# A VectorE subtraction moved ahead of a rank step and two maxima in the first stage of a graph-transformer kernel

## The chip, the cores and the metric

The kernel runs on one core of a Trainium2 chip. The metric is device time in microseconds (us) of one execution. Engine names: PE is TensorE, DVE is VectorE, ACT is ScalarE, POOL is GpSimd, SP is SyncE. Each engine runs its own instruction stream in order; semaphores tie the streams together.

## The reference

The input is 8192 nodes of 512 features and 131072 edges. The parts that matter here, cut short (`mm` is a matrix product):

```
xn = layernorm(x)
h = mm(xn, weight.T)                          # "graph projection"; summed over the edges:
gnn = segment_sum(edge_weight * h[dst], src)
z = layernorm(xn) * g1 + be1
q, k, v = split(mm(z, Wqkv) + bqkv)           # 8 heads of 64
k_prime = exp(k @ Pmat - rowmax(k @ Pmat))    # 256 features a head
kv = k_prime.T @ v ; k_sum = sum(k_prime)     # over all 8192 nodes
...                                           # attention, MLP, residuals: second stage
out = x + ffn(layernorm(x + gnn + mix))       # third stage
```

## The kernel before

Three stages follow one another. The change touches the first, `a_chunk`, which runs 16 times (one time before a loop, two a pass in the loop, one time behind it), each time on 512 nodes held as 4 tiles of 128. Numbers are kept as two f16 halves (high and low), and a product is three matmuls (high x high, high x low, low x high).

In one chunk PE computes q (4 products), k (4), v (4), and then for each of 4 pairs of heads, h = 0 to 3:

- features e(4h) to e(4h+3), one for each tile (L1496, twelve short matmuls for two of them at a time);
- the graph projection g(h) of tile h (L1426, twelve matmuls of 512 columns);
- from h = 1 on, the product kv(h-1) of the exponentials with v (L1520), and for h = 1 and 2 eight transposes for the next chunk (L1487).

Beside that stand 16 rank steps a chunk (L1507 and L1509, two matmuls each), part of a counting sort of the edges by destination. Rank steps 8 to 15 (`RANK_E`) stand ahead of and behind each g(h).

The results land in four PSUM banks, used in turn in a fixed order, `MM_A`: q0 to q3, k0 to k3, v0 to v3, then e0 e1 e2 e3 g0, e4 e5 e6 e7 g1, and so on. Before PE writes into a bank it waits for whoever reads the result four places earlier in that order (`a_bank`, `e_banks`, `a_wait`):

```
elif name == "g":
    pe.wait_ge(ga_lo, j * NT + (k + 1))
else:
    pe.wait_ge(exp_made, j * MS + (k + 1))
```

So e(4h+2) and e(4h+3), which PE does as one step, wait for the exponential of e(4h-1) and for `ga_lo` of g(h-1); and g(h) waits for the exponential of e(4h).

Who empties the banks: for each e, DVE takes the row maxima (`maxima`, L1099), then ACT the exponential in two halves (L721). For each g, ACT writes the high half (L728, semaphore `ga_hi`), then DVE the low half: `g_low` (L1077) reads the bank and the high half and sets `ga_lo`. For each rank step DVE reduces the rank bank (L1042, `rank_free`) and builds the one-hot tile of the step after next (L1033). DVE also adds kv into its sum (`kv_add`, L1062) and makes the low half of the transposes (`zt_low_a`, L1050), two of each for h = 2 and 3. ACT does its exponentials and the high halves in the order of `MM_A`.

After a chunk's 16 rank steps DVE works out 64 columns of addresses (L1125, `addr_made`), and POOL scatters the edges by 64 indirect transfers (L632). The second stage's first chunk does not need the sorted edges; the ones after it do.

Of the kernel before, what the change touches and what calls it, by code (L numbers as in the profile page):

```python
# [141 lines left out]
def build(nc, x, src, dst, ew, wgT, wqkv, bqkv, pmat, wproj, bproj, w1, b1, w2, b2, g1, be1, g2, be2,  # L142
# [15 lines left out]
    with ExitStack() as ctx:  # L158
# [168 lines left out]
        def hold(eng, s, value):  # L327

            eng.wait_ge(s, value)
            eng.sem_inc(idle, 1)  # L330
# [5 lines left out]
        def mm_a(i, key):  # L336
            return i * len(MM_A) + (MM_A[key] + 1)
# [517 lines left out]
        def _(dve):  # L855
# [3 lines left out]
            def link(ins):  # L859

                ch.step(ins)
                hold(dve, dve_done, ch.value())

            def settle():
                hold(dve, dve_done, ch.value())
# [126 lines left out]
            def norm_stats(i):  # L992

                hold(dve, x_loaded, i * 16 + 16)
                for t in range(NT):
                    last = vec.bn_stats(stats[:, t, :], xz[:, t, :])
                link(last)
                for t in range(NT):
                    last = vec.bn_aggr(mv[:, t, :], stats[:, t, :])
                link(last)  # L1000

            def norm_root(i):


                if not (isinstance(i, int) and i == 0):
                    hold(dve, z_made, i * NT)
                link(vec.tensor_scalar(nv[:, 0, :], mv[:, :, 1], EPS, None, ALU.add))
                link(vec.scalar_tensor_tensor(nv[:, 1, :], nv[:, 0, :], EPS, mv[:, :, 1], ALU.mult, ALU.add))
                link(vec.tensor_scalar(ng[:, :, :], nv[:, :, :].bitcast(I32), 1, None, ALU.logical_shift_right))
                link(vec.tensor_scalar(nr[:, :, :].bitcast(I32), ng[:, :, :], -1.0, float(0x5F3759DF),  # L1010
                                       ALU.mult, ALU.add))
                for _ in range(3):
                    link(vec.scalar_tensor_tensor(nh[:, :, :], nr[:, :, :], -0.5, nr[:, :, :], ALU.mult, ALU.mult))
                    link(vec.tensor_tensor(nh[:, :, :], nh[:, :, :], nv[:, :, :], ALU.mult))
                    link(vec.scalar_tensor_tensor(nr[:, :, :], nh[:, :, :], 1.5, nr[:, :, :], ALU.add, ALU.mult))

            def norm_put(i, par):

                if not (isinstance(i, int) and i == 0):
                    hold(dve, xn_stored, i * 16)  # L1020
                for t in range(NT):
                    last = vec.tensor_scalar(xn[:, t, :], xz[:, t, :], mv[:, t, 0:1], nr[:, 0, t:t + 1],
                                             ALU.subtract, ALU.mult)
                last.then_inc(xn_made, 1)
                link(vec.tensor_tensor(nh[:, 0, :], nr[:, 0, :], nr[:, 1, :], ALU.mult))
                vec.scalar_tensor_tensor(invs[:, par, :], nh[:, 0, :], 1.0 / WS, nv[:, 1, :], ALU.mult, ALU.mult)
                hold(dve, xn_made, i + 1)
                vec.scalar_tensor_tensor(shift[:, :], mv[:, :, 0], -1.0, nr[:, 1, :], ALU.mult, ALU.mult)\
                    .then_inc(z_ready, 1)
                hold(dve, z_ready, i + 1)  # L1030

            def rank_onehot(i, r):
                vec.tensor_tensor(  # L1033
                    onehot[:, r % 2, :, :],
                    bucket[:, bass.ds(i * CCOLS + r * SORT_COLS, SORT_COLS)].unsqueeze(1)
                    .broadcast_to([P, BLOCKS, SORT_COLS]), block_ids[:, :, :], ALU.is_equal)\
                    .then_inc(onehot_made, 1)

            def rank(i, r):

                hold(dve, rank_full, i * SORT_STEPS + (r + 1))
                vec.tensor_reduce(pos[:, r * SORT_COLS:(r + 1) * SORT_COLS],  # L1042
                                  ps[:, RANK_BANK, :].rearrange("p (b c) -> p c b", c=SORT_COLS), X, ALU.max)\
                    .then_inc(rank_free, 1)
                if r + 2 < SORT_STEPS:
                    rank_onehot(i, r + 2)

            def zt_low_a(i, par, k):
                hold(dve, za_hi, i * KB + (k + 1))
                vec.tensor_tensor(zT[par][:, 1, k, :], ps[:, TR0 + k % 2, :], zT[par][:, 0, k, :], ALU.subtract)\  # L1050
                    .then_inc(za_lo, 1)
# [6 lines left out]
            def kv_add(i, h):  # L1058
                hold(dve, kv_full, i * PAIRS + (h + 1))
                to = kv[:, 2 * h:2 * h + 2, :, :].rearrange("p h c e -> p (h c e)")  # L1060

                vec.scalar_tensor_tensor(to, ps[:, KV_BANK, 0:4 * VW], 1.0 / float(NF) ** 0.5, to,  # L1062
                                         ALU.mult, ALU.add).then_inc(kv_free, 1)

            def a_chunk(i, par, last=False):
                settle()
                rank_onehot(i, 0)
                rank_onehot(i, 1)

                def qk_low(u, to, j):  # L1070
                    hold(dve, qk_hi, i * 8 + (u + 1))
                    vec.tensor_tensor(to[:, 1, j, :], tmp[:, u % MMB, :], to[:, 0, j, :], ALU.subtract)\
                        .then_inc(qk_lo, 1)

                def g_low(h):
                    hold(dve, ga_hi, i * NT + (h + 1))
                    vec.scalar_tensor_tensor(hb[:, h, 1, :], mm_bank(MM_A["g", h]), invs[:, par, h:h + 1],  # L1077
                                             hb[:, h, 0, :], ALU.mult, ALU.subtract).then_inc(ga_lo, 1)
                for j in range(4):
                    qk_low(j, qT, j)  # L1080
                    if j in RANK_Q:
                        rank(i, RANK_Q[j])
                if not last:
                    norm_stats(i + 1)
                for j in range(4):
                    qk_low(4 + j, kT, j)
                    if j in RANK_K:
                        rank(i, RANK_K[j])
                    if j == 1 and not last:
                        norm_root(i + 1)  # L1090
                if not last:
                    norm_put(i + 1, 1 - par)
                for r in RANK_V:
                    rank(i, r)

                def maxima(h, t):
                    m = NT * h + t
                    hold(dve, mm_full, mm_a(i, ("e", m)))
                    vec.tensor_reduce(nmax[:, m, :], mm_bank(MM_A["e", m]).rearrange("p (e f) -> p e f", e=2),  # L1099
                                      X, ALU.max, negate=True).then_inc(max_made, 1)  # L1100
                for h in range(PAIRS):
                    if h:
                        rank(i, RANK_E[h - 1][1])
                    maxima(h, 0)
                    maxima(h, 1)
                    if h:
                        g_low(h - 1)
                    if h >= 2:
                        kv_add(i, h - 2)
                        if not last:  # L1110
                            zt_low_a(i + 1, 1 - par, 2 * h - 4)
                            zt_low_a(i + 1, 1 - par, 2 * h - 3)
                    maxima(h, 2)
                    maxima(h, 3)
                    rank(i, RANK_E[h][0])
                rank(i, RANK_E[PAIRS - 1][1])
                g_low(PAIRS - 1)
                kv_add(i, PAIRS - 2)
                hold(dve, rank_free, i * SORT_STEPS + (SORT_STEPS + 1))
                link(vec.tensor_scalar(posi, pos, -OWN, RANK_UNIT, ALU.add, ALU.mult))  # L1120
                vec.tensor_scalar(posl, posi, P - 1, None, ALU.bitwise_and)
                link(vec.tensor_scalar(post, posi, 7, None, ALU.logical_shift_right))
                link(vec.tensor_scalar(pos, post, -2.0, float(2 * TILES - 1), ALU.mult, ALU.add))
                link(vec.scalar_tensor_tensor(pos, post, 2.0, pos, ALU.mult, ALU.min))
                vec.scalar_tensor_tensor(addr[:, bass.ds(i * CCOLS, CCOLS)], posl, float(TILES), pos,  # L1125
                                         ALU.mult, ALU.add).then_inc(addr_made, 1)
                hold(dve, addr_made, i + 1)
                kv_add(i, PAIRS - 1)
                hold(dve, kv_free, i * PAIRS + (PAIRS + 1))
# [676 lines left out]
```

## Time and profile before

| what | value |
|---|---|
| time, median of 3 runs | 4277.62 us |
| lowest and highest of the runs | 4265.6 and 4284.99 us |
| the profiled execution, its own time | 4277.52 us |
| its span, first to last instruction | 4275.5 us |
| mean granted TensorE clock over the span | 0.928 |

The profile is one execution taken by the hardware profiler. A granted clock of 1.00 is 2.4 GHz, 0.50 is 1.2 GHz; a value between is a mean over a stretch that holds both. In a timeline, one line is a run of like instructions: start, time from the first start to the last end, engine, line of the kernel, operation, result and operands, count, and in brackets the idle time ahead of it and what ended it. Neighbouring instructions of an engine overlap a little, so a step is best read from start to start.

### The profile page before, as it was taken

To read this page: it belongs to the slowest core of one execution; us is meant where nothing else is said; L and a number is where in the kernel's file an instruction comes from. 1 tells how busy PE (TensorE), PEld (TensorE's weight loads), DVE (VectorE), ACT (ScalarE), POOL (GpSimd) and SP (SyncE) were. 2 spreads that over 40 slices of the span, in tenths; PEclk is the share of its full clock that TensorE was granted. 3 is DMA by queue.
4 is the path that set the end of the run, shared out by engine and by line. 5 is a ranking of instruction groups with operands and counts; after the bars stand their busy time and mean duration, and the time that the engine had idled before them with its cause. 6 is when DMAs were issued, how large, how long until landed. Compare 5 with 4: busy or idle time off the path is not lost.

```text
span 4275.5 us, 84211 instructions
## 1 busy us (share of the span) xinstructions
PE 3724.2 (87%) x21046; PEld 1903.5 (45%) x21046; DVE 2559.6 (60%) x6189; ACT 1438.0 (34%) x2670; POOL 2216.3 (52%) x2217
## 2 busy tenths in 40 slices
PE   6398888889998888788889888988898888888999
PEld 2144444454444444444444444434444444444455
DVE  5645444444545444466676667666766766676576
ACT  0233333333333333322323232323232323233586
POOL 1116666656666666655555555555555556452000
PEclk9689899888989888899999999999999999999999
DMA  2211111111111110256665656656665666563454
GB/s 77 84 51 49 44 42 42 51 52 42 51 42 51 42 42 22 85 175 188 179 197 170 192 181 190 184 186 181 182 185 174 198 180 192 174 196 113 152 188 148
DMA packets 244533, 531.85 MB, mean 124 GB/s; under 512 B 78420, under 2 KB 78548, under 8 KB 239512
## 3 DMA queue, kind: packets, MB, share of 16 engines
q0 software_dynamic: 124928, 303.70, 24.8%
q1 hardware_dynamic: 110616, 205.18, 14.0%
q10 hardware_dynamic: 8448, 16.78, 1.0%
q8 instruction: 215, 3.52, 0.3%
q14 instruction: 326, 2.67, 0.2%
HBM read 420.83 MB, written 104.66 MB: 123 GB/s over the span
## 4 chain that ended last, share of the span: by engine, by line
PE 61%; DVE 14%; issue 13%; ACT 4%; DMA 3%; DVEq 3%; POOL 1%; SPq 0%; ACTq 0%; POOLq 0%
PE ps L1426 36%; PE ps L1520 6%; PE ps L1608 4%; PE ps L1694 3%; PE ps L1758 2%; DMA arena<-h_d,slots 2%; PE ps L1496 2%; PE ps L1509 2%; DVE arena L1154 1%; PE ps L1443 1%; PE ps L1507 1%; PE ps L1702 1%; POOL arena L640 1%; DVEq L1154 1%; DVE arena L1279 1%
## 5 line engine op out<-in xcount | busy, mean ns | idle before, releaser
L640 POOL DMA_INDIRECT arena<-h_d,slots x1152 | 1173.6, 1019 | 952.3 <-PE ps L1608 658.4
L632 POOL DMA_INDIRECT slots_d<-edge x1024 | 1001.8, 978 | 640.2 <-issue 331.2
L1608 PE MATMUL ps<-arena 128*64 128x512 f16 x3456 | 500.6, 400 | 95.6 <-DVE arena L1154 56.2
L1165 DVE SCALAR_TENSOR_TENSOR arena<-arena,keep,ps 128x512 f32<-128x512 f32 x576 | 427.1, 742 | 219.2 <-PE ps L1608 149.1
L752 ACT ACTIVATE arena<-ps,nmax 128x256 f32<-128x256 f32 x512 | 214.9, 471 | 728.9 <-DVE nmax L1263 728.9
L1426 PE MATMUL ps<-arena 128*128 128x512 f16 x1536 | 401.1, 421 | 14.4 <-ACT arena L721 12.9
L1426 PE MATMUL ps<-arena,w_s 128*128 128x512 f16 x1536 | 349.6, 386 | 26.6 <-DVE arena L1317 26.6
L1154 DVE SCALAR_TENSOR_TENSOR arena<-lane_ids,slots 128x128 f16<-128x128 f32 x1156 | 351.9, 345 | 0.2 <-DVE slots L1329 0.2
L1042 DVE TENSOR_REDUCE slots<-ps 128x4 f32<-128x512 f32 x256 | 175.6, 686 | 289.5 <-PE ps L1509 284.6
L1426 PE MATMUL ps<-w_s,arena 128*128 128x512 f16 x1536 | 342.4, 380 | 1.2 <-DVE arena L1317 1.2
L1694 PE MATMUL ps<-kv,arena 128*128 128x65 f32 x2048 | 276.7, 279 | 54.7 <-DVE arena L1256 54.3
L1608 PEld LDWEIGHTS ps<-arena 128*64 128x64 f16 x3456 | 153.6, 111 | 360.2 <-issue 179.4
L1694 PEld LDWEIGHTS ps<-kv,arena 128*128 128x128 f32 x2048 | 252.5, 194 | 109.0 <-issue 99.2
L1520 PE MATMUL ps<-arena 128*128 128x65 f32 x2048 | 278.6, 301 | 11.7 <-DVE kv L1062 11.7
L1520 PEld LDWEIGHTS ps<-arena 128*128 128x128 f32 x2048 | 269.5, 216 | 24.9 <-issue 24.9
L1426 PEld LDWEIGHTS ps<-arena 128*128 128x128 f16 x1536 | 156.6, 107 | 239.4 <-issue 93.4
L1099 DVE TENSOR_REDUCE nmax<-ps 128x2 f32<-128x512 f32 x256 | 162.9, 682 | 163.9 <-PE ps L1496 162.9
L721 ACT ACTIVATE arena<-ps,nmax 128x256 f32<-128x256 f32 x512 | 198.9, 476 | 161.1 <-DVE nmax L1099 161.1
L1317 DVE TENSOR_TENSOR arena<-arena 128x512 f16<-128x512 f32 x192 | 132.1, 690 | 201.9 <-ACT arena L744 200.5
L1426 PEld LDWEIGHTS ps<-arena,w_s 128*128 128x128 f16 x1536 | 147.5, 99 | 225.1 <-DVE arena L1317 34.2
L1263 DVE TENSOR_REDUCE nmax<-ps 128x2 f32<-128x512 f32 x256 | 174.6, 682 | 99.5 <-PE ps L1426 91.2
L1426 PEld LDWEIGHTS ps<-w_s,arena 128*128 128x128 f16 x1536 | 149.3, 98 | 186.7 <-issue 7.7
(217 smaller groups left out, 5137.5 us busy)
## 6 DMA issues: line engine op xcount, KB each, us to landing
arena<-h_d,slots POOLq DMA_INDIRECT x1152
arena<-qT_d SPq DMA_DIRECT2D x17, 1024.0 KB, 6.9
arena<-xn_d SPq DMA_DIRECT2D x17, 1024.0 KB, 5.9
agg_d<-arena SPq DMA_DIRECT2D x129, 128.0 KB
arena<-in_x SPq DMA_DIRECT2D x16, 1024.0 KB, 5.3
xn_d<-arena SPq DMA_DIRECT2D x16, 1024.0 KB, 4.4
qT_d<-arena SPq DMA_DIRECT2D x16, 1024.0 KB
h_d<-arena SPq DMA_DIRECT2D x16, 1024.0 KB, 4.3
```

What stands on the lines that cost most here:

```text
L632: pool.indirect_dma_start(out=slots_d, out_offset=bass.IndirectOffsetOnAxis(ap=addr[:, c:c + 1], axis=0), in_=rec[:, c, :], in_offset=None ...
L640: pool.indirect_dma_start(out=ring[:, gr % GS, t, :], out_offset=None, in_=h_d, in_offset=bass.IndirectOffsetOnAxis(ap=slots[:, gr * GT + ...
L721: ins = a.activation(kp[:, h % 2, t, e * NF:(e + 1) * NF], mm_bank(MM_A["e", m])[:, e * NF:(e + 1) * NF], ACT.Exp, bias=nmax[:, m, e:e + 1])
L752: ins = a.activation(qp[:, n % 2, e * NF:(e + 1) * NF], bank_b(i, ("e", n))[:, e * NF:(e + 1) * NF], ACT.Exp, bias=nmax[:, n, e:e + 1])
L1042: vec.tensor_reduce(pos[:, r * SORT_COLS:(r + 1) * SORT_COLS], ps[:, RANK_BANK, :].rearrange("p (b c) -> p c b", c=SORT_COLS), X, ALU.max)\
L1154: last = vec.scalar_tensor_tensor(oh[:, b * SUP + t, :, :], lane_ids[:, :].unsqueeze(1).broadcast_to([P, 2, LANES]), slots[:, bass.ds(c, 1 ...
L1165: vec.scalar_tensor_tensor(acc[:, k % AR, :], acc[:, (k - 1) % AR, :], keep[:, bass.ds(s, 1)], ps[:, SEG0 + k % 2, :], ALU.mult, ALU.add). ...
L1263: vec.tensor_reduce(nmax[:, n, :], bank_b(i, ("e", n)).rearrange("p (e f) -> p e f", e=2), X, ALU.max, negate=True).then_inc(max_made, 1)
L1426: ins = mm(bank, lhs[p], rhs[q], start=start and c == 0, stop=c == n - 1)
L1520: ins = mm(ps[:, KV_BANK, r * VW:(r + 1) * VW], kp[:, h % 2, t // 2 * 2 + e, f:f + P], v[:, t, 2 * h + e, :], start=t == 0, stop=t == NT - 1)
L1608: ins = mm(ps[u * LANES:(u + 1) * LANES, SEG0 + k % 2, :], oh[:, k % 2 * SUP + u, p, :], ring[:, gr % GS, k % GSUP * SUP + u, q * D:(q + 1 ...
L1694: ins = mm(att_out[:, e, :], qpT[:, m % 2, e * 2 + c, :], kv[:, 2 * h + e, c, :], start=(c == 0), stop=(c == 1))
```

## The change

In the loop over h, `g_low(h - 1)` moves from behind the second maximum to the front, ahead of the second rank step of h-1. It now stands ahead of one rank step (reduction and, but for the last, a one-hot) and two maxima on DVE's queue. `g_low(3)`, behind the loop, stays where it is. No other engine's program changes, and no instruction is added or taken away.

```
                 for h in range(PAIRS):
                     if h:
+                        g_low(h - 1)
                         rank(i, RANK_E[h - 1][1])
                     maxima(h, 0)
                     maxima(h, 1)
-                    if h:
-                        g_low(h - 1)
                     if h >= 2:
                         kv_add(i, h - 2)
```

## Rows read from the trace of the kernel before

**Rows 1.** Waits in stage one, 243.6 to 1721.7: total us, times, longest.

```profile
POOL slots_d L632 <- DVE edge L1125: 309.1, 16, 133.4
...
PE ps L1496 <- DVE arena L1077: 111.2, 48, 2.5
...
PE ps L1507 <- DVE slots L1042: 10.5, 28, 0.5
```

**Rows 2.** PE's timeline, h = 1, 2 and 3 of one chunk.

```profile
916.58 0.83 PE L1496 MATMUL ps<-pbd,arena 64*128 64x256 f16 x12
919.74 0.83 PE L1496 MATMUL ps<-pbd,arena 64*128 64x256 f16 x12 [2.33 <-DVE arena L1077]
920.50 0.39 PE L1507 MATMUL ps<-slots,below 128*128 128x512 f16 x1
...
921.15 2.76 PE L1426 MATMUL ps<-arena,slots 128*128 128x512 f16 x12
...
924.39 3.79 PE L1520 MATMUL ps<-arena 128*128 128x65 f32 x32
...
928.99 0.83 PE L1496 MATMUL ps<-pbd,arena 64*128 64x256 f16 x12
932.06 1.16 PE L1496 MATMUL ps<-pbd,arena 64*128 64x256 f16 x12 [2.24 <-DVE arena L1077]
...
942.85 0.83 PE L1496 MATMUL ps<-pbd,arena 64*128 64x256 f16 x12
946.19 1.46 PE L1496 MATMUL ps<-pbd,arena 64*128 64x256 f16 x12 [2.52 <-DVE arena L1077]
```

**Rows 3.** DVE's timeline, h = 1 and 2 of that chunk.

```profile
916.80 0.69 DVE L1042 TENSOR_REDUCE slots<-ps 128x4 f32<-128x512 f32 x1 [2.65 <-PE ps L1509]
917.41 0.41 DVE L1033 TENSOR_TENSOR slots<-slots,block_ids 128x512 f16<-128x512 f16 x1
917.75 1.28 DVE L1099 TENSOR_REDUCE nmax<-ps 128x2 f32<-128x512 f32 x2
918.94 0.74 DVE L1077 SCALAR_TENSOR_TENSOR arena<-ps,invs,arena 128x512 f16<-128x512 f32 x1
...
929.97 1.29 DVE L1099 TENSOR_REDUCE nmax<-ps 128x2 f32<-128x512 f32 x2 [4.33 <-PE ps L1496]
931.18 0.74 DVE L1077 SCALAR_TENSOR_TENSOR arena<-ps,invs,arena 128x512 f16<-128x512 f32 x1
931.84 0.42 DVE L1062 SCALAR_TENSOR_TENSOR kv<-ps,kv 128x260 f32<-128x260 f32 x1
...
934.56 0.68 DVE L1042 TENSOR_REDUCE slots<-ps 128x4 f32<-128x512 f32 x1
```

**Rows 4.** ACT's timeline, h = 1 of that chunk and what follows g(1).

```profile
916.14 0.69 ACT L728 ACTIVATE arena<-ps,invs 128x512 f16<-128x512 f32 x1 [0.67 <-PE ps L1426]
918.55 1.57 ACT L721 ACTIVATE arena<-ps,nmax 128x256 f32<-128x256 f32 x4 [1.72 <-DVE nmax L1099]
...
923.96 0.69 ACT L728 ACTIVATE arena<-ps,invs 128x512 f16<-128x512 f32 x1 [0.86 <-PE ps L1426]
```

**Rows 5.** Windows: length, busy us (count) of PE, PEld, DVE, ACT, POOL, granted clock, DMA share, GB/s.

```profile
890.00:909.50 19.50, 18.69 (x85) 7.30 (x82) 11.65 (x34) 4.92 (x9) 14.93 (x16) 1.00 0.18 56
929.00:932.00 3.00, 0.82 (x13) 0.49 (x12) 2.03 (x4) 1.96 (x6) 2.31 (x3) 1.00 0.02 1
932.00:934.20 2.20, 2.14 (x14) 0.88 (x14) 2.20 (x5) 0.39 (x2) 1.67 (x2) 0.60 0.03 1
...
958.00:965.00 7.00, 6.50 (x34) 6.07 (x35) 1.80 (x8) 0.00 (x0) 3.21 (x4) 0.62 0.31 83
1299.09:1336.38 37.29, 30.20 (x202) 17.46 (x201) 18.19 (x32) 13.65 (x32) 24.93 (x26) 0.86 0.11 30
1394.09:1432.60 38.51, 31.70 (x202) 17.89 (x201) 18.01 (x32) 13.65 (x32) 24.46 (x25) 0.82 0.12 29
```

**Rows 6.** POOL's timeline: the first scatter of the last chunk's addresses.

```profile
1720.18 0.95 POOL L632 DMA_INDIRECT slots_d<-edge  x1 [5.68 <-DVE edge L1125]
```

More of the change, by code:

```diff
@@ L1102, in a_chunk @@
                     if h:
+                        g_low(h - 1)
                         rank(i, RANK_E[h - 1][1])
@@ L1105, in a_chunk @@
                     maxima(h, 1)
-                    if h:
-                        g_low(h - 1)
                     if h >= 2:
```

## The prediction

> **What bounds the kernel now.** I read the waits of the first stage first, because the change touches nothing else. PE is the engine to follow there: it is busy 30.20 of 37.29 us in one stretch of a chunk and 31.70 of 38.51 in another, against 18 for DVE, 14 for ACT and 25 for POOL [rows 5]. Of what PE waits for, one entry stands out: the features L1496 wait for `g_low` L1077 48 times, 111.2 us in all [rows 1]. That is three waits in each of 16 chunks, 111.2 / 16 = 6.95 us a chunk, and they are the three places that the change touches (h = 1, 2, 3).
>
> Second, the timelines of PE, DVE and ACT over one chunk, side by side, to see why PE waits. At h = 1 the high half of g(0) is finished at 916.14 + 0.69 = 916.83 [rows 4], but DVE begins the low half only at 918.94, behind a rank reduction, a one-hot and two maxima [rows 3]. PE's second feature step starts at 919.74, 0.06 us after the low half's end, with 2.33 us idle [rows 2]. At h = 2 it is plainer still: the high half of g(1) is there at 923.96 + 0.69 = 924.65 [rows 4], DVE then sits idle for 4.33 us until 929.97, waiting for the features whose maxima come first in its order, and makes the low half at 931.18 [rows 3]. PE has meanwhile run out of work for 2.24 us; at h = 3 for 2.52 [rows 2]. These waits come from the order of DVE's queue, not from DVE's load.
>
> Third, the windows, for the clock. Ahead of the wait at h = 2 it is 1.00, right behind it 0.60 over 2.2 us [rows 5], and the same feature step that takes 0.83 us takes 1.16 and 1.46 behind these waits [rows 2]. So a wait here is paid twice, as idle time and as half speed after it.
>
> **The change part by part.** No instruction is added or removed, so no engine's busy time changes as such, and no DMA is issued by the moved step. What changes is when things end.
>
> *h = 1.* The new start of `g_low` is the high half's end, 916.83, and a semaphore's way. ACT to DVE I take as 0.15, the way from PE's features (928.99 + 0.83 = 929.82) to the maxima at 929.97 [rows 2, 3]; so 916.98, end 917.72, and PE's second step starts at 917.78. PE itself would be ready at 916.58 + 0.76 = 917.34 (0.76 is the start of the feature step to that of the rank step, 919.74 to 920.50 [rows 2]), so 0.44 us of wait remains. What is late next: the rank reduction, the one-hot and the maxima now queue behind `g_low`. From starts to starts that is 0.66 (931.18 to 931.84), 0.61 (916.80 to 917.41) and 0.34 (to 917.75) [rows 3], so the first maximum starts at 918.59 instead of 917.75. ACT's exponential follows the start of the maximum by 0.80 (917.75 to 918.55 [rows 3, 4]), and its two halves take about 0.84 (the four take 1.57). e(4) is thus free at 920.23, and g(1), which writes into its bank, starts at 920.27 with 0.04 for the semaphore. PE would be ready for it 1.41 us after the features (919.74 to 921.15), at 919.19: a new wait of 1.08. Net at h = 1: g(1) starts at 920.27 instead of 921.15, a gain of 0.88, not of 2.33.
>
> A rule of the Trainium skill that speaks against the change bears here: "TensorE: Matmul & The Clock Gate", section "Architectural detail: the array is 16× 32×32, not 1× 128×128", has VectorE as a strict first-in first-out engine. So the rank reduction, whose input is there at 916.80, cannot pass a `g_low` that waits. Could it pass, the first maximum would stay at 917.75, g(1) would start at about 919.43, and 0.84 us more a chunk (13 us in all) would be gained; the sum here goes by the order in the rows.
>
> *h = 2.* `g_low(1)` starts at about 924.8 and is over long before PE needs it; that wait goes entirely, under the 4.33 us in which DVE was idle [rows 3]. Next late is again an exponential: g(2) needs that of e(8). Counted from the start of the feature step: maximum at 0.98 (928.99 to 929.97), exponential at 0.98 + 0.80 = 1.78, done 2.62, g(2) at 2.66. PE is ready at 0.76 + 1.41 = 2.17, so 0.49 of new wait. Today g(2) would start, at full clock, 3.07 + 1.41 = 4.48 after the same step (928.99 to 932.06). One thing more: the rank step behind g(2) needs the reduction of the one before it. DVE does this 934.56 - 929.97 = 4.59 after the maximum today [rows 3], 0.66 earlier with `g_low` gone from there: 0.98 + 3.93 + 0.69 = 5.60, and 0.06 for the semaphore, 5.66. PE is there at 2.66 + 2.6 = 5.26 (g and its rank step take 3.24, 921.15 to 924.39, and the rank step 0.65 of it [rows 2]), a wait of 0.40. Net 4.48 - 2.66 - 0.40 = 1.42.
>
> *h = 3.* The same with today's 3.34 (942.85 to 946.19 [rows 2]): 3.34 + 1.41 - 2.66 - 0.40 = 1.69.
>
> *The waits together.* 0.88 + 1.42 + 1.69 = 3.99 in this chunk, whose three waits are 7.09; for the mean of 6.95 take 3.85, times 16 = 62 us. Bounds: nothing, if each wait moves to the next semaphore in full; 111 us, if none of the new waits is there.
>
> *The clock.* Full-speed time from the first features of h = 1 to the third kv product: three times 0.76 + 1.41 + 3.24 = 5.41, and twice 4.60 for kv and the transposes (924.39 to 928.99), 25.4 us. Two such stretches last 37.29 and 38.51 [rows 5]; less 25.4 and 6.95 for the waits, 4.9 and 6.2 us go to half speed, 5.55 a chunk. The last chunk, which has no transposes, I leave out: 15 x 5.55 = 83 us. How much returns the trace does not show; the bounds are 0 and 83. The nearest rows: behind waits of 2.24 the clock falls; the rank steps between v products wait up to 0.5 [rows 1] in a stretch that keeps 1.00; but behind the third kv product, where PE is idle 7.00 - 6.50 = 0.50, it is 0.62 [rows 5]. The new waits of h = 2 and 3 (0.49 and 0.40) stand beside feature and f16 products, nearer to the first kind; those of h = 1 (0.44 and 1.08) are between. I take two thirds, 55 us.
>
> *The end of the stage.* POOL's scatters follow the chunks. In 16 waits for addresses they lose 309.1 us, of which 133.4 is the first [rows 1], so (309.1 - 133.4) / 15 = 11.7 a chunk is free; 3.85 + 55 / 16 = 7.3 saved a chunk fits under it. Only the last chunk is tight: POOL was free 5.68 us ahead of it [rows 6], so some 2 us of that chunk's saving are lost again, where the second stage waits for sorted edges.
>
> Sum: 62 + 55 - 2 = 115. The profiled execution took 4277.5 us, the median of the runs shown is 4277.6: 4277.5 - 115 = 4162.5, rounded **4163**.
>
> **The rivals.**
>
> *The clock does not come back* (the new waits, though short, stand in the same light stretches): 4277.5 - 62 = 4216. For it: the fall behind a wait of only 0.50. Against: the stretch of v products with waits as long. Chance 0.25.
>
> *The new waits stay out* (the exponentials are quicker than I add up): 111 + 83 = 194, but POOL then sets the pace, at most 11.7 x 16 = 187, so about 4095. Against: at h = 2 the chain of maximum and exponential is made of measured steps. Chance 0.04.
>
> *No change*: `g_low` is not held by its place but by ACT's high half. That would leave 4277. Against: 918.94 - 916.83 = 2.1 us between the two at h = 1, over 6 at h = 2. Chance 0.04.
>
> *Slower*: DVE, standing at `ga_hi`, holds up the maxima and with them the exponential that g(1) waits for. It decides at one point: if the high half is seen later than 916.83 + 0.88 = 917.71, h = 1 loses. At 919.0 it would lose 1.3 us a chunk, 21 us in all; with the gains of h = 2 and 3 gone the same way the time is 4298. Against: DVE has 4.33 us idle at h = 2, so a late high half would have to be that late there too. Chance 0.04.
>
> **How the numbers follow.** The forecast, waits about halved and most of the clock back, has 0.63. The range reaches on the slow side to the clock rival and a little past it, 4222, and on the fast side to the whole clock term, 4277.5 - 62 - 83 = 4132, so 4130. Outside are the no-change and slower cases, the case of 4095, and tails. A difference under 0.5% (21 us) is about what a measurement of this kernel cannot tell from none. Faster: 0.63 + 0.25 + 0.04 = 0.92; same 0.04; slower 0.04.
>
> **What would show it.** The wait of L1496 for L1077 falls from 111 us to some 7, all at h = 1. New entries: L1426 waiting for the exponentials L721 by some 1.1 us at h = 1 and 0.5 at h = 2 and 3 (about 33 us in the stage), and L1507 waiting 0.4 for the reduction L1042 behind g(2) and g(3). DVE's `g_low` at h = 2 and 3 stands ahead of the rank reduction, inside what was idle time. Feature steps behind the old places take 0.83 us; stretches like the two of [rows 5] last 30 to 31 us at a clock over 0.93. The second and third stage last as before. The prediction is wrong if those stretches still show 0.82 to 0.86, or if waits for L721 are as long as those they replace.

## The result, and the profile after

| | before | changed |
|---|---|---|
| time, median of 4 runs each | 4271.61 us | 4104.38 us |
| lowest and highest | 4258.57, 4284.99 us | 4087.91, 4105.95 us |
| span of the profiled execution | 4275.5 us | 4100.7 us |
| mean granted clock over the span | 0.928 | 0.957 |

The ratio is 0.9607, with a 95% interval from 0.9576 to 0.9639: 167 us faster by the medians, 174.8 us by the two spans. The forecast was 4163 us in a range of 4130 to 4222, so the direction was right and the gain half as large again as the sum had it; the time lies 26 us below the range.

The spans can be cut at the same three places in both profiles: the first features of the first chunk, the last kv product of the last chunk, and the first sum over edges. The windows are these (columns as in [rows 5]), first of the changed kernel, with two stretches h = 1 to 3 of single chunks ahead:

```profile
1347.70:1376.44 28.74, 25.84 (x201) 16.43 (x200) 17.93 (x32) 13.19 (x32) 21.76 (x23) 1.00 0.14 39
1429.10:1457.83 28.73, 25.85 (x201) 16.52 (x200) 17.93 (x32) 13.19 (x32) 21.74 (x23) 1.00 0.03 3
241.18:1539.31 1298.13, 1197.68 (x7277) 658.50 (x7277) 702.76 (x1542) 498.30 (x997) 934.90 (x952) 0.97 0.17 50
1539.31:1655.82 116.51, 84.39 (x452) 51.03 (x452) 51.74 (x140) 41.83 (x78) 79.61 (x81) 0.85 0.30 98
1655.82:4100.70 2444.88, 2194.55 (x12801) 1098.39 (x12801) 1654.95 (x4246) 845.62 (x1555) 1163.58 (x1152) 0.97 0.58 178
```

and of the kernel before:

```profile
243.57:1717.90 1474.33, 1314.02 (x7278) 702.75 (x7277) 704.92 (x1542) 504.14 (x997) 939.09 (x960) 0.89 0.15 44
1717.90:1832.48 114.58, 82.48 (x453) 49.17 (x453) 51.64 (x139) 41.88 (x78) 70.80 (x72) 0.88 0.31 102
1832.48:4275.50 2443.02, 2193.61 (x12801) 1098.81 (x12801) 1653.59 (x4246) 846.91 (x1555) 1167.49 (x1152) 0.97 0.58 178
```

The first stage is 1474.3 - 1298.1 = 176.2 us shorter; what follows it is 3.8 us longer, and what stands ahead of it 2.4 us shorter (241.18 against 243.57). DVE, ACT and POOL do the same work in it; PE's busy time falls by 116.3 us though it runs the same matmuls, and the clock goes from 0.89 to 0.97. In the two single stretches, which answer to 37.29 at 0.86 and 38.51 at 0.82 [rows 5], the clock is 1.00 throughout.

What PE waits for in the first stage (total, times, longest), to be read beside [rows 1]:

```profile
POOL slots_d L632 <- DVE edge L1124: 133.7, 13, 122.0
...
PE ps L1425 <- ACT arena L721: 57.6, 64, 1.6
...
PE ps L1506 <- DVE slots L1042: 17.0, 58, 0.5
PE ps L1519 <- DVE kv L1062: 11.7, 16, 0.7
PE ps L1425 <- issue: 7.2, 4, 2.1
...
PE ps L1495 <- DVE arena L1077: 6.9, 16, 0.5
```

and two lines of the kernel before that [rows 1] does not have:

```profile
PE ps L1426 <- ACT arena L721: 24.8, 16, 1.6
...
PE ps L1426 <- issue: 2.1, 3, 1.6
```

(Lines behind the moved one are numbered one lower than before: L1425 is the L1426 of before, L1495 the L1496.) The wait for the low half went from 111.2 us in 48 times to 6.9 in 16, all at h = 1. The wait of g for an exponential stands at 57.6; 24.8 of it was there before, the one at h = 0, so 32.8 is new. The wait of a rank step for the reduction grew from 10.5 to 17.0. Net 111.2 - 6.9 - 32.8 - 6.5 = 65.0 us. Idle time that the profile puts down to no wait ("issue") grew by 5.1 us; it stands where the loop starts over, and the experiments on the chunk's end come back to it. The account closes: 116.3 us less busy time and 65.0 less waiting, less 5.1, are the 176.2. POOL's scatters wait for addresses 133.7 - 122.0 = 11.7 us after the first, where it was 175.7: they now run nearly without a break.

PE's timeline of one chunk of the changed kernel, as in [rows 2]:

```profile
924.48 0.83 PE L1495 MATMUL ps<-pbd,arena 64*128 64x256 f16 x12
925.78 0.83 PE L1495 MATMUL ps<-pbd,arena 64*128 64x256 f16 x12 [0.47 <-DVE arena L1077]
926.54 0.39 PE L1506 MATMUL ps<-slots,below 128*128 128x512 f16 x1
...
928.18 2.76 PE L1425 MATMUL ps<-arena 128*128 128x512 f16 x12 [0.92 <-ACT arena L721]
...
931.42 3.79 PE L1519 MATMUL ps<-arena 128*128 128x65 f32 x32
...
936.01 1.48 PE L1495 MATMUL ps<-pbd,arena 64*128 64x256 f16 x24
...
938.70 2.76 PE L1425 MATMUL ps<-arena 128*128 128x512 f16 x12 [0.55 <-ACT arena L721]
941.66 0.39 PE L1506 MATMUL ps<-slots,below 128*128 128x512 f16 x1 [0.20 <-DVE slots L1042]
```

At h = 2 the 24 feature matmuls now stand in one group without a wait between them; they are followed by 0.55 for the exponential and 0.20 for the reduction. And DVE's, as in [rows 3]:

```profile
924.88 0.75 DVE L1077 SCALAR_TENSOR_TENSOR arena<-ps,invs,arena 128x512 f16<-128x512 f32 x1 [2.82 <-ACT arena L728]
925.55 0.68 DVE L1042 TENSOR_REDUCE slots<-ps 128x4 f32<-128x512 f32 x1
926.14 0.42 DVE L1033 TENSOR_TENSOR slots<-slots,block_ids 128x512 f16<-128x512 f16 x1
926.48 2.48 DVE L1099 TENSOR_REDUCE nmax<-ps 128x2 f32<-128x512 f32 x4
...
931.82 0.75 DVE L1077 SCALAR_TENSOR_TENSOR arena<-ps,invs,arena 128x512 f16<-128x512 f32 x1 [1.94 <-ACT arena L728]
...
936.99 1.29 DVE L1099 TENSOR_REDUCE nmax<-ps 128x2 f32<-128x512 f32 x2 [3.49 <-PE ps L1495]
```

DVE now stands idle for ACT's high half (2.82 and 1.94 us) and then idle again for the features (3.49): the low half fell into time that was idle anyway.

For the experiments below I cut each chunk at four starts in PE's timeline: the first features of h = 0, the first of h = 1, the third kv product, and the third q product of the next chunk (that is, behind the 24 matmuls of the first two). Means over the 13 chunks from the second to the fourteenth, in us:

| kernel | h = 0 | h = 1 to 3 | third kv to the end of the second q | rest |
|---|---|---|---|---|
| before | 7.63 | 37.67 | 18.04 | 31.78 |
| changed | 6.98 | 28.73 | 17.06 | 31.80 |
| ahead at h = 1 only | 7.11 | 34.87 | 17.64 | 31.76 |
| ahead at h = 2, 3 only | 7.37 | 32.16 | 15.60 | 31.76 |
| old order, waits filled | 7.25 | 32.48 | 16.22 | 31.76 |
| behind the rank step | 6.98 | 28.54 | 17.26 | 31.80 |

### The profile page after: what moved, and what is told of

Same layout as the page of the kernel before. It is cut to its first block, busy times and chain, and to the rows that moved or that the text cites. A ratio compares the mean times of both kernels' runs of the same rounds, so it can differ in the third digit from the quotient of the medians.

```text
span 4100.7 us, 84211 instructions
## 1 busy us (share of the span) xinstructions
PE 3606.3 (88%) x21046; PEld 1860.0 (45%) x21046; DVE 2558.6 (62%) x6189; ACT 1430.8 (35%) x2670; POOL 2217.5 (54%) x2217
## 4 chain that ended last, share of the span: by engine, by line
PE 56%; DVE 16%; issue 15%; ACT 5%; DMA 3%; DVEq 3%; SPq 2%; POOL 1%; ACTq 0%; POOLq 0%
PE ps L1425 33%; PE ps L1519 6%; PE ps L1607 4%; PE ps L1757 3%; PE ps L1693 3%; DMA arena<-h_d,slots 2%; DVE arena L1153 2%; PE ps L1495 1%; DVE slots L1042 1%; DVE nmax L1099 1%; PE ps L1508 1%; POOL arena L640 1%; PE ps L1701 1%; DVEq L1153 1%; PE ps L1442 1%
## 5 line engine op out<-in xcount | busy, mean ns | idle before, releaser
L1425 PE MATMUL ps<-arena 128*128 128x512 f16 x1536 | 358.6, 388 | 30.4 <-ACT arena L721 28.9
L1425 PE MATMUL ps<-arena,w_s 128*128 128x512 f16 x1536 | 353.6, 389 | 27.0 <-DVE arena L1316 27.0
L1425 PE MATMUL ps<-w_s,arena 128*128 128x512 f16 x1536 | 342.4, 380 | 1.2 <-DVE arena L1316 1.2
L1519 PE MATMUL ps<-arena 128*128 128x65 f32 x2048 | 257.8, 287 | 11.7 <-DVE kv L1062 11.7
L1519 PEld LDWEIGHTS ps<-arena 128*128 128x128 f32 x2048 | 249.0, 202 | 25.0 <-issue 17.8
L1425 PEld LDWEIGHTS ps<-arena,w_s 128*128 128x128 f16 x1536 | 148.5, 100 | 228.2 <-DVE arena L1316 34.3
L1425 PEld LDWEIGHTS ps<-arena 128*128 128x128 f16 x1536 | 146.0, 100 | 222.1 <-ACT arena L721 38.7
L1262 DVE TENSOR_REDUCE nmax<-ps 128x2 f32<-128x512 f32 x256 | 174.9, 684 | 100.1 <-PE ps L1425 93.7
L1425 PEld LDWEIGHTS ps<-w_s,arena 128*128 128x128 f16 x1536 | 149.2, 98 | 186.8 <-issue 7.7
L761 ACT ACTIVATE arena<-ps 128x512 f32<-128x512 f32 x256 | 152.8, 597 | 229.6 <-PE ps L1680 229.4
```

The lines of the kernel that those rows point to most:

```text
L1262: vec.tensor_reduce(nmax[:, n, :], bank_b(i, ("e", n)).rearrange("p (e f) -> p e f", e=2), X, ALU.max, negate=True).then_inc(max_made, 1)
L1425: ins = mm(bank, lhs[p], rhs[q], start=start and c == 0, stop=c == n - 1)
L1519: ins = mm(ps[:, KV_BANK, r * VW:(r + 1) * VW], kp[:, h % 2, t // 2 * 2 + e, f:f + P], v[:, t, 2 * h + e, :], start=t == 0, stop=t == NT - 1)
```

## The experiments

Theory: a wait of PE is paid twice, as idle time and as half speed behind it, and the change removes both. The rivals: the gain comes from the order alone, with the clock following other work; or the clock turns on one of the waits.

**Half the change, and the other half.** First the low half ahead at h = 1 only (`if h == 1` in front, `if h >= 2` at the old place):

```
                 for h in range(PAIRS):
+                    if h == 1:
+                        g_low(h - 1)
                     if h:
                         rank(i, RANK_E[h - 1][1])
                     maxima(h, 0)
                     maxima(h, 1)
-                    if h:
+                    if h >= 2:
                         g_low(h - 1)
```

> The low half goes ahead at h = 1 only; h = 2 and 3 keep the old order. Theory: every wait is paid at its own place, as idle time and as half speed behind it. In the changed kernel h = 1 waits 0.47 and 0.92 us where it waited 2.33 to 2.42 before: 1.0 us a chunk, 16 us. Half speed at h = 1 stands in half of the chunks, about 2.9 us each in a stretch of 10.74 against 7.8, and that started at h = 0, so between 0 and 23 us come back. Expected 4235 to 4260, the stretch h = 1 to 3 at 36 to 37 us where it was 37.7. Rival: the clock as a whole turns on one wait a chunk, and removing the first gives most of the gain: below 4190.

Measured: 4219.59 us against 4272.42 for the kernel before on the same chip, ratio 0.9868 (0.9835 to 0.9901), 53 us faster where 12 to 37 was expected. The rival's figure, below 4190, is not reached. The stretch h = 1 to 3 is 2.8 us shorter a chunk, 45 us in all; the wait removed is 1.0 of it, and the rest is speed. The other part of the 53 us lies outside: the stretch at h = 0 is 8.67 us long in 6 of the first 15 chunks before, and in one here.

Then ahead at h = 2 and 3 only, with the two conditions exchanged.

> The low half goes ahead at h = 2 and 3 only. Theory: two waits of 2.24 and about 2.4 us become 0.55 + 0.20 each, 3.1 us a chunk, 50 us; half speed behind them, some 3.5 us a chunk, comes back, 56 us. Expected 4150 to 4185 and the features of h = 3 no longer at 1.46 us. Rival (one wait a chunk decides on the clock): the wait left at h = 1 keeps the half speed in the whole stretch, and only the 50 us come, 4220.

Measured: 4141.42 us, ratio 0.9692 (0.9665 to 0.9719), 131 us faster, 9 us below what the theory gave; the rival's 4220 is out. The stretch is 29.6 to 29.7 us in two chunks and 32.4 to 32.8 in the other 13 of the first 15, and 25.4 of work and its own waits of 2.4 + 1.5 make 29.3: the wait left at h = 1 is mostly still followed by some 3 us of half speed, but sometimes by none. The two halves add up to 53 + 131 = 184 us, near the 167 of the whole, so there is no single wait on which the clock turns. They do not add up exactly: half speed at h = 0 and at the chunk's end differs between these kernels too.

**The order of before, with the idle time filled.** Eight matmuls into the bank whose features come next, ahead of the wait for the low half:

```
                 if list(MM_A)[u][0] != list(MM_A)[u + 1][0]:
                     a_wait(u, i)
+                    if list(MM_A)[u + 1][0] == "g":
+                        for _ in range(8):
+                            mm(mm_bank(u), wqkv_s[:, 0, 0, 0:P], zT[par][:, 0, 0, :], start=True, stop=True)
                 a_wait(u + 1, i)
```

> The kernel before with its old order, and eight f16 matmuls of 512 columns put into each of the three waits for the low half, into the bank whose features follow and overwrite them (some 1.7 us of work at full clock, thrown away). The waits stay, as the features still start when the low half is done; only the idle time in them shrinks. Theory: half speed comes from PE standing idle there, so the stretch h = 1 to 3 falls from 37.7 to about 33 us (25.4 of work, 7 of waits and filler, 0.4) and its granted clock goes to near 1.00: 75 to 80 us faster, 4190 to 4200, and down to 4170 if the half speed at h = 0 and at the chunk's end eases as it did in the changed kernel. Rival: the gain is the order's, the clock only follows other work: no faster than before, 4270 or slower by what the filler delays.

Measured: 4161.18 us, ratio 0.9751 (0.9725 to 0.9777): 111 us faster with 384 more matmuls (8 x 48) and nothing moved, 9 us below the lowest that was expected. PE's timeline at h = 2 (L1552 is the filler):

```profile
1140.12 0.83 PE L1496 MATMUL ps<-pbd,arena 64*128 64x256 f16 x12
1140.88 1.90 PE L1552 MATMUL ps<-arena 128*128 128x512 f16 x8
1143.10 0.83 PE L1496 MATMUL ps<-pbd,arena 64*128 64x256 f16 x12 [0.32 <-DVE arena L1077]
1143.86 0.39 PE L1507 MATMUL ps<-slots,below 128*128 128x512 f16 x1
```

The second step starts 2.98 us after the first, against 3.07 in [rows 2]: the low half is hardly earlier. But it takes 0.83 us and not 1.16 or 1.46, and two stretches h = 1 to 3 are these:

```profile
1127.71:1159.99 32.28, 31.14 (x226) 18.38 (x225) 18.01 (x32) 13.65 (x32) 24.36 (x27) 1.00 0.12 34
1216.45:1249.08 32.63, 31.13 (x225) 18.37 (x225) 18.01 (x32) 13.64 (x32) 22.98 (x24) 1.00 0.13 34
```

32.3 and 32.6 us at a clock of 1.00, on average 32.48: the 25.4 of work and 7.0 of old waits, and no half speed left. This separates the two costs: the time that PE stood idle, once filled, is followed by no half speed here, and speed alone was 37.67 - 32.48 = 5.2 us a chunk in this stretch, 83 us in all, the full size of the prediction's bound. The order gives the rest: 32.48 - 28.73 = 3.75 us a chunk, 60 us. The rival is out: with the old order kept, the clock came back.

**Behind the rank step.** The low half behind the rank reduction and its one-hot, ahead of the maxima:

```
                     if h:
-                        g_low(h - 1)
                         rank(i, RANK_E[h - 1][1])
+                        g_low(h - 1)
                     maxima(h, 0)
```

> The low half goes behind the rank reduction and its one-hot and ahead of the two maxima. Theory: what held PE was the two maxima, not the rank step; at h = 1 the low half ends at about 0.8 us later than in the changed kernel, so the features wait 1.2 instead of 0.47, but the first maximum comes 0.15 earlier and so does the product behind it: within 5 us of the changed kernel, 4100 to 4107. Rival (each step on VectorE ahead of the low half costs its length): 0.8 us a chunk slower than the changed kernel or more, 4117 and above.

Measured: 4104.64 us, ratio 0.9614 (0.9584 to 0.9644), as for the changed kernel and as expected; the rival's 4117 is out. The waits in the first stage:

```profile
PE ps L1425 <- ACT arena L721: 42.3, 48, 1.6
PE ps L1495 <- DVE arena L1077: 19.1, 16, 1.3
PE ps L1506 <- DVE slots L1042: 16.8, 58, 0.7
```

The low half is waited for 12.2 us longer than in the changed kernel (19.1 against 6.9), the exponential 15.3 us less (42.3 against 57.6). At h = 1 both kinds of work end in the same exponential, so the order of the two ahead of the maxima is of no account; what counted was to come ahead of the maxima.

**What is next: the chunk's end, and POOL.** Half speed remains from the third kv product to the end of the second q product, 17.06 us where a chunk at full speed takes 13.93. There PE waits 0.73 us for a sum on DVE; in the kernel before:

```profile
958.50 5.94 PE L1520 MATMUL ps<-arena 128*128 128x65 f32 x32 [0.73 <-DVE kv L1062]
```

One kernel puts the last kv product into another bank, so that it need not wait:

```
             def kv_product(i, h):
+                kv_bank = TR0 if h == PAIRS - 1 else KV_BANK
...
-                pe.wait_ge(kv_free, i * PAIRS + (h + 1))
+                pe.wait_ge(kv_free, i * PAIRS + (h + 1 if h < PAIRS - 1 else h))
```

with the transposes of the next chunk's stretch h = 1 waiting for that sum, and the last kv product for the low halves of the transposes.

> The changed kernel, with the last kv product of a chunk in the bank of the next chunk's first transposes (free by then), so that it does not wait for the sum of the third one: the wait of 0.73 us ahead of it goes. Theory: the half speed at the chunk's end, 17.06 us on average from the third kv product to the end of the second q product against 13.93 in the chunks that keep full speed, follows this wait; the stretch falls to about 13.2 in every chunk, and a chunk to about 81 us. But POOL's scatters take about 83.9 us a chunk and now become late: the wait for sorted edges in the second stage takes what PE gains, so the time is 4090 to 4104. Rival one: PE alone sets the pace, 16 x 3.9 = 62 us faster than the changed kernel, 4042. Rival two: the half speed comes from the kv products as such, the stretch stays at 16 to 17 us and the time at 4095 to 4105.

Another keeps the wait and fills it:

```
                 pe.wait_ge(exp_made, i * MS + (h * NT + NT))
+                if h == PAIRS - 1:
+                    for _ in range(3):
+                        mm(mm_bank(MM_A["e", MS - 3]), wqkv_s[:, 0, 0, 0:P], zT0[:, 0, 0, :], start=True, stop=True)
```

> The changed kernel, with three f16 matmuls of 512 columns (0.65 us of work, written into a bank that is free there and thrown away) ahead of the last kv product's wait, which stays. Theory: half speed at the chunk's end follows the 0.73 us of idle time, so the stretch from the third kv product to the second q product goes from 17.06 to 13.9 us; the time, as POOL then sets the pace, 4090 to 4104. Rival: it comes from the kv products as such: the stretch stays at 16 to 17 us.

Measured: 4085.96 us, ratio 0.9577 (0.9548 to 0.9606), and 4103.57 us, ratio 0.9601 (0.9582 to 0.9620). The first lies 4 us below what was expected, the second inside it. The stretch falls from 17.06 to 14.51 and 15.29 on average. In 9 of the first 15 chunks it is at full speed in both (13.0 and 13.9 us), the same 9; so it is in 5 of 15 in the changed kernel.

The other six are the third, fifth, and so on to the thirteenth chunk: those behind which the loop starts over. There PE stands idle 1.7 to 2.2 us ahead of the next q product, without a wait that the profile shows. So it is, with 1.5 to 2.2 us, in all six profiles of kernels with the other bank or the filler, those below included. In the later profile of the kernel with the other bank, over the first stage and at the first of the six places:

```profile
PE ps L1425 <- issue: 11.6, 6, 2.1
```

```profile
442.20 7.36 PE L1520 MATMUL ps<-arena 128*128 128x65 f32 x64
451.50 5.35 PE L1425 MATMUL ps<-slots,arena 128*128 128x512 f16 x24 [1.94 <-issue]
```

Here the stretch is 15.13 us without any half speed, 13.02 of work and the idle time. At four of the six places of the first kernel and three of the second, half speed comes with the idle time. So wherever the loop does not start over, the theory holds: without the wait, or with it filled, each of the 9 chunks keeps full speed, in all six profiles. The rival is out, as the kv products stand there unchanged. What the theory left out is a second idle time, at the loop's turn. In the kernel before, where PE mostly comes there at half speed, it shows in three of the six chunks only, with 0.2 to 1.6 us. What it comes from, the runs do not show.

That the second kernel takes as long as the changed one, though its first stage is 23 us shorter (1275.1 against 1298.1), has two parts. Its first sums over edges wait 15.6 us for gathered rows, 11.7 of it at once, where the changed kernel waits 4.3; and from there to the end it takes 2458.1 us where the changed kernel takes 2444.9. The first kernel has the same first stage (1275.2) and as long a wait (14.1 us at once), and takes 2435.2 behind it. No edit touches that last piece, and the intervals of the two kernels overlap: they are not told apart.

The third kernel has the other bank and, on ACT, the four rows of the next chunk's input behind the high half of g(0):

```
-                if not last:
-                    make_z(i + 1)
                 for h in range(PAIRS):
...
                         .then_inc(ga_hi, 1)
+                    if h == 0 and not last:
+                        make_z(i + 1)
```

> The changed kernel, with the last kv product in the other bank, and ScalarE's four rows of the next chunk's normalised input moved from ahead of the exponentials of h = 0 to behind the high half of g(0), so that g(0) waits for an exponential 0.5 us instead of 1.6. Theory: PE's part of a chunk falls to 80 us, POOL's scatters at 83.9 us a chunk set the end of the first stage: 4085 to 4104, with a wait for sorted edges of 60 to 90 us in the second stage. Rival: PE sets the pace: 86 us faster than the changed kernel, 4018.

> As the kernel with both moves, but POOL scatters only 48 of the 64 columns of a chunk's edges and leaves the others out (the sorted list then holds empty places, and the sums over edges lack a quarter of them; everything else is done as before). This shows the pace of PE without the scatters' limit. Theory: 4015 to 4030, with the wait for sorted edges gone. Rival: the time stays at 4085 to 4104, and something else than the scatters holds the end.

Measured: 4091.62 us, ratio 0.9579 (0.9560 to 0.9599), and with a quarter of the scatters left out 4058.66, ratio 0.9495 (0.9479 to 0.9511). In the kernel with both moves PE ends the first stage earlier still, and then waits, 41.0 us where 60 to 90 were expected (PE's waits from 1400 on, POOL's in the first stage, and the place itself in PE's timeline):

```profile
PE ps L1612 <- DMA arena<-h_d,slots: 41.0, 5, 37.4
...
POOL slots_d L632 <- DVE edge L1124: 121.6, 2, 121.3
```

```profile
1644.47 1.49 PE L1612 MATMUL ps<-arena 128*64 128x512 f16 x6 [37.41 <-DMA arena<-h_d,slots]
```

POOL waits for addresses twice in all, 0.3 us beside the first time: the scatters are one unbroken chain, and the first sum over edges stands 37.4 us until what they lead to has landed. With a quarter of them left out, so that the sums lack a quarter of the edges:

```profile
PE ps L1614 <- DMA arena<-h_d,slots: 4.5, 4, 1.5
...
POOL slots_d L634 <- DVE edge L1126: 392.7, 16, 123.0
```

The wait is gone, and the time falls by 33 us. So from here on it is POOL that decides when the sums over edges begin, as expected. The 4015 to 4030 expected of PE alone were too low. They took PE's first stage to be some 74 to 89 us shorter than the changed kernel's, and it is 49 us shorter (1248.95 against 1298.13). The reason is not half speed at the chunk's end, of which this run has none. In part it is the six turns of the loop, with 1.5 to 1.9 us idle each, and the stretch h = 1 to 3, which is 29.25 us on average where it was 28.73.

**The three on one chip.** The changed kernel, the one with the other bank, and the one with both moves.

> The changed kernel once more, for a comparison on one chip with the two that follow. Expected 4095 to 4110, as before.

> The kernel with the last kv product in the other bank, once more. If PE's shorter first stage still counts up to where the scatters end: 10 to 20 us faster than the changed kernel on the same chip. If the scatters already hold the end: the same within 5 us.

> The kernel with both moves, once more. PE's part is a further 25 us shorter than with the bank alone; if POOL's scatters set the pace, no faster than that one, within 10 us.

Measured against the kernel before (4273.76 us): 4107.27 us, ratio 0.9608 (0.9593 to 0.9623); 4094.76 us, ratio 0.9587 (0.9565 to 0.9609); 4090.22 us, ratio 0.9568 (0.9553 to 0.9584). The intervals of the first and the last do not overlap: with both moves the kernel is some 17 us faster than the changed one. The one with the bank alone lies between them and is told apart from neither, so whether its 12.5 us are a gain stays open. Where the time goes is seen in the traces: with both moves PE's first stage is 19.5 us shorter than with the bank alone (1252.99 against 1272.50), yet the first sum over edges starts no earlier (1642.3 against 1641.0), after a wait of 37.2 us at once instead of 14.2. POOL's chain takes it back.

## Why the prediction was wrong

*What bounds the kernel, and the three waits.* Right. The waits were DVE's order, and they went: the wait for the low half to 6.9 us, where "some 7" was written.

*The waits' sum.* Right within 3 us: 62 forecast, 65.0 measured. Each new wait came where it was put: at h = 1 0.47 and 0.92 (0.44 and 1.08 forecast), at h = 2 and 3 0.55 and 0.20 (0.49 and 0.40). New waiting for exponentials is 32.8 us (33 forecast). On DVE the reduction, whose input PE had finished at 924.55, starts at 925.55, 0.67 after the start of the low half that stands ahead of it. This agrees with the rule that VectorE takes its work strictly in order (the Trainium skill, "TensorE: Matmul & The Clock Gate", section "Architectural detail: the array is 16× 32×32, not 1× 128×128"). But the 13 us that it was to cost are not to be had by putting the rank step first, as the run behind the rank step shows.

*The clock.* This is the step that failed, by its size. The sum took two thirds of 83 us, 55. The stage gave 176.2 - 65.0 = 111 us beside the waits: 116 us less busy time, less the 5 us of idle time at the loop's turn. Two errors make the difference. The first: in the stretch h = 1 to 3 all of the half speed went, not two thirds; the new waits of 0.2 to 0.9 us are not followed by half speed there (28.73 us, clock 1.00, in chunk after chunk). The likeness to the third kv product was the wrong row to lean on: behind it the clock does fall, but the wait there is 0.73 us, not the 0.50 that the sum read off a window, and it stands among other matmuls. What came back there is (37.67 - 28.73) - 65.0 / 16 = 4.88 us a chunk, 78 us in 16, against the 55. The second: the 83 was the bound for this stretch alone. Half speed stood also at h = 0 and at the chunk's end, and the sum, and with it the fast end of the range, took both as fixed. They gave (7.63 - 6.98) + (18.04 - 17.06) = 1.63 us a chunk, 26 us in 16, and some more in the first and the fifteenth chunk, which the means leave out. The rival of 4095 came near the measured time, but not by its mechanism: the new waits are there. That POOL would have capped it is right in kind (its own sum, 4277.5 - 187, is 4090.5).

*Why those two places gave.* In part. Nothing that precedes h = 0 differs between the kernels: the same products, then a wait of 1.6 us. Yet g(0) runs at half speed in 6 of the first 15 chunks before and in none in the changed kernel's first profile. In its later profile it does in 2, and in the two profiles of the kernel with the other bank, which changes nothing ahead of h = 0, in 8 and 7: it moves from execution to execution. In the three profiles with ACT's rows moved, where that wait is 0.72 us, it is in none of 45. So the half speed there goes with the wait, but the runs do not show what decides in which chunk it comes. At the chunk's end it follows the wait of 0.73 us in 14 of 15 chunks before and in 7 in the changed kernel, with the wait the same; in 3 more it comes only at the loop's turn. The run with the filled waits, which moves nothing, has 7.25 and 16.22 in these two places, so they follow the rest of the chunk somehow; how stays open.

*The end of the stage.* The 2 us put down for POOL were not there. The piece from the last kv product to the first sum over edges is longer, 116.51 us against 114.58, but that is the kv product itself, at half speed 5.68 us where it was 3.76; the first sum over edges waits 2.94 us for its one-hot tile in both. That POOL would be the next bound was in the rivals, at a saving of 187 us; the runs with shorter first stages, by 199 us and more against the kernel before, show that it binds there.

## What to carry to other kernels

A wait of the matmul engine can have two prices, and the second can be the larger: here 65 us of idle time went and some 111 us of half speed with it. Measure that second price over the whole stage, not only behind the wait at hand, and find out by filling the idle time with throw-away matmuls how much of it there is. When a place stays slow, sort its chunks before you take a mean: here, once the wait was gone, the slow ones were exactly those behind which the loop starts over. And once a stage gets shorter, look for the chain beside it that kept pace unseen; here a row of scatters with 11.7 us a chunk to spare held up the sums by 14 us after one more move, and took back most of the next.

## What was not expected of the hardware

Throw-away work made the kernel faster: 384 extra matmuls of 512 columns took 111 us off. And the same wait behind the same work (1.6 us at h = 0) is followed by a clock of 1.2 GHz in some chunks and of 2.4 GHz in others, in one execution. In the kernel before, the twelve matmuls of g(0) take 2.76 us in the second chunk and 4.45 in the third:

```profile
343.59 2.76 PE L1426 MATMUL ps<-arena,slots 128*128 128x512 f16 x12 [1.61 <-ACT arena L721]
...
436.86 4.45 PE L1426 MATMUL ps<-arena 128*128 128x512 f16 x12 [1.61 <-ACT arena L721]
```
